# W_qkv loaded and split in eight pieces, the other weights moved behind the first steps

## What was changed

W_qkv comes in eight pieces of 512 columns, two loads each (one for each half of its rows), in the order 0, 6, 4, 1, 2, 3, 5, 7: first q columns, first v columns, first k columns, then the rest. Piece n is staged in the slot of q_operands that step n fills with q. ScalarE makes the high parts of four pieces ahead of the first step and of four more at the ends of segments (0, 0) (its start), (1, 3), (2, 3), (3, 3); VectorE makes the low parts of the first four, GpSimd those of the last four, for which ScalarE also writes the scaled float32 values back. The zeroing of q_operands and the load of the bias rows are cut into eight, one for each slot, each behind its piece. A projection in the first iteration waits for its piece alone. The loads of the small weights are issued in step 2 and those of W_out in steps 3 and 4, behind the copies of k and q of that step; ScalarE splits them at the ends of segments (4, 3), (5, 3) and (6, 3), with copies back, and GpSimd makes their low parts before its first work of the pipeline. GpSimd's zeroing of k_hi_aug now waits until the first layernorm is done.

```diff
 X_LOAD = 1
+W_COLS = 512
+W_ORDER = (0, 6, 4, 1, 2, 3, 5, 7)
+DVE_PARTS = 4
+W_AT = {(0, 0): 4, (1, 3): 5, (2, 3): 6, (3, 3): 7}
+SMALL_AT, WO_AT = (4, 3), {(5, 3): 0, (6, 3): 1}
 ST1_AT = {(4 + t, 2): t for t in range(T)}
...
         block = ctx.enter_context(nc.Block())
+        def staged_w(c, part):
+            slot = qab[:, c, W_ORDER[part], :, :]
+            return slot.rearrange("p a b -> p (a b)").bitcast(F32)
+        def w_cols(part):
+            return slice(W_ORDER[part] * W_COLS, (W_ORDER[part] + 1) * W_COLS)
+        def w_low_done(part):
+            return (w_lo, part + 1) if part < DVE_PARTS else (w_lo_pool, part - DVE_PARTS + 1)
         def at(count):
...
             sp.sem_inc(y_out, FREE)
-            stage = [qa, qb]
             sp.dma_start(xt[:, :, :], x_src(0)).then_inc(x_in, 16)
             sp.dma_start(ident[:, :], ident_d).then_inc(ident_in, 16)
-            for c in range(DC):
-                sp.dma_start(stage[c][:, :, :, :].rearrange("p a b c -> p (a b c)").bitcast(F32),
-                             w_qkv[c * P:(c + 1) * P, :]).then_inc(w_in[c], 16)
-            for half in range(2):
+            for part in range(len(W_ORDER)):
+                for c in range(DC):
+                    sp.dma_start(staged_w(c, part), w_qkv[c * P:(c + 1) * P, w_cols(part)]).then_inc(w_in[part], 16)
+                if part == DVE_PARTS - 1:
+                    sp.dma_start(causal[:, :], causal_d).then_inc(const_in, 16)
+                    sp.dma_start(ident_b[:, :], ident_b_d).then_inc(const_in, 16)
+                    sp.dma_start(b1c[:, :], b1).then_inc(const_in, 16)
+                    sp.dma_start(b2b[:, :], b2.rearrange("(o d) -> o d", o=1).to_broadcast([P, D])).then_inc(const_in, 16)
+            def load_small():
+                small = p_hi[:, :, :, :].rearrange("p a b c -> p (a b c)").bitcast(F32)
+                for r in range(2):
+                    rows = slice(r * RANK, (r + 1) * RANK)
+                    sp.dma_start(small[rows, 0:FF], v1).then_inc(small_in, 16)
...
+            def load_wo(half):
                 sp.dma_start(staged_wo[half],
-                             w_out[half * KV // 2 * P:(half + 1) * KV // 2 * P, :].rearrange("(c p) n -> p c n", p=P)).then_inc(w_in[2], 16)
...
-            sp.wait_ge(zeroed, 1)
-            sp.wait_ge(k_rows, 2)
-            sp.dma_start(qb[AUG0:AUG0 + AUG, :, :, :].rearrange("p a b c -> p (a b c)"), q_aug).then_inc(qaug_in, 16)
+                             w_out[half * KV // 2 * P:(half + 1) * KV // 2 * P, :].rearrange("(c p) n -> p c n", p=P)).then_inc(wo_in[half], 16)
+            def first_use(r):
+                sp.wait_ge(*w_low_done(W_ORDER.index(r)))
+                sp.wait_ge(zeroed, W_ORDER.index(r) + 1)
+                sp.dma_start(qb[AUG0:AUG0 + AUG, r, :, :].rearrange("p b c -> p (b c)"),
+                             q_aug[:, r * 2 * S:(r + 1) * 2 * S]).then_inc(qaug_in[r], 16)
             def body(i, mode):
...
                     g = i * KV + s
+                    if mode == FIRST and s == 1:
+                        sp.wait_ge(k_rows, 2)
                     if mode in (FIRST, MID):
...
                         r = s % RING
+                        if mode == FIRST and s < RING:
+                            first_use(r)
                         if s % 2 == 0 and SEG * (i * KV + s - 7) > 0:
...
                         sp.dma_start(xacc[:, t, :], x_src(i.value())[:, t, :]).then_inc(xres_in[t], 16)
+                    if mode == FIRST and s == 2:
+                        load_small()
+                    if mode == FIRST and s in (3, 4):
+                        load_wo(s - 3)
                     if s == X_LOAD and mode in (FIRST, MID):
...
             proj_free = {PROJ["x", pair]: (lo_ln1, pair + 1) for pair in range(2)}
-            pe.wait_ge(split_done, 3)
             def body(i, mode):
...
                         pe.wait_ge(qdup_in[r], at(Q_DMAS * 16 * use))
+                        if mode == FIRST and s - 2 < RING:
+                            pe.wait_ge(qaug_in[r], 16)
                         if s % 2 == 0:
...
                     last.then_inc(pe_av, 1)
+                def weights(part):
+                    if mode == FIRST:
+                        pe.wait_ge(*w_low_done(W_ORDER.index(part)))
                 def project(bank, col, semaphore):
+                    weights(col // W_COLS)
                     for c in range(DC):
...
                     col = QD + KD + half * 512
+                    weights(col // W_COLS)
                     for c in range(DC):
...
                         pe.wait_ge(k_rows, 2)
-                        pe.wait_ge(qaug_in, 16)
                     if mode == FIRST and s == 6:
...
                         pe.wait_ge(set_done, 1)
+                    if mode == FIRST and s == OUT_LAG:
+                        pe.wait_ge(wo_lo, 2)
                     for n in range(SEG):
...
                 return nc.scalar.activation(out_ap, in_ap, ACT.Copy, scale=scale)
-            for c, stage in enumerate((qa, qb)):
-                act.wait_ge(w_in[c], 16)
-                src = stage[:, :, :, :].rearrange("p a b c -> p (a b c)").bitcast(F32)
-                copy(wqkv[0][:, c, :], src, W_SCALE).then_inc(split_hi, 1)
+            def high_w(part):
+                act.wait_ge(w_in[part], 16 * DC)
+                for c in range(DC):
+                    last = copy(wqkv[0][:, c, w_cols(part)], staged_w(c, part), W_SCALE)
+                    if part >= DVE_PARTS:
+                        last = copy(staged_w(c, part), staged_w(c, part), W_SCALE)
+                last.then_inc(w_hi, 1)
+            for part in range(DVE_PARTS):
+                high_w(part)
             def high_x(b, pair):
...
             high_x(0, 1)
-            act.wait_ge(w_in[2], 32)
-            for half in range(2):
-                last = copy(wo[0][:, half * KV // 2:(half + 1) * KV // 2, :], staged_wo[half], WO_SCALE)
-            last.then_inc(split_hi, 1)
...
-            act.wait_ge(const_in, 64)
+            def high_wo(half):
+                act.wait_ge(wo_in[half], 16)
+                copy(wo[0][:, half * KV // 2:(half + 1) * KV // 2, :], staged_wo[half], WO_SCALE)
+                copy(staged_wo[half], staged_wo[half], WO_SCALE).then_inc(wo_hi, 1)
+            def high_small():
+                act.wait_ge(small_in, 96)
+                small = p_hi[:, :, :, :].rearrange("p a b c -> p (a b c)").bitcast(F32)
+                for high, raw in ((v1s[0][:, :], small[:, 0:FF]),
...
+                    copy(high, raw, FFN_SCALE)
+                    last = copy(raw, raw, FFN_SCALE)
+                last.then_inc(small_hi, 1)
             def body(i, mode):
...
                         act.wait_ge(set_done, 1)
+                        act.wait_ge(const_in, 64)
                     for n in range(SEG):
+                        if mode == FIRST and (s, n) == (0, 0):
+                            high_w(W_AT[s, n])
                         if n == q_segment(s) + 1 and mode in (FIRST, MID):
...
                             copy(pp[0:RANK, t * P:(t + 1) * P], proj("p", t)[0:RANK, 0:P], 1.0 / FFN_SCALE).then_inc(hi_pp, 1)
+                        if mode == FIRST and s > 0:
+                            if (s, n) in W_AT:
+                                high_w(W_AT[s, n])
+                            if (s, n) == SMALL_AT:
+                                high_small()
+                            if (s, n) in WO_AT:
+                                high_wo(WO_AT[s, n])
             iterations("act", act, body)
...
                 nc.vector.tensor_scalar(veps[:, :], agg[:, :, 1], EPS, None, ALU.add).then_inc(ve1, 1)
+                low_w(0)
                 dve.wait_ge(rs1, 1)
...
                                             ALU.subtract, ALU.mult).then_inc(xn_done, 1)
+            def low_w(part):
+                dve.wait_ge(w_hi, part + 1)
+                for c in range(DC):
+                    last = low(wqkv[1][:, c, w_cols(part)], staged_w(c, part), wqkv[0][:, c, w_cols(part)], W_SCALE)
+                last.then_inc(w_lo, 1)
             dve.sem_inc(y_done, FREE)
             dve.sem_inc(lo_qf, FREE)
-            nc.vector.memset(nhalf[:, :], -0.5).then_inc(split_done, 1)
+            nc.vector.memset(nhalf[:, :], -0.5).then_inc(nhalf_set, 1)
             ln1_first()
-            for c, stage in enumerate((qa, qb)):
-                dve.wait_ge(split_hi, at(c + 1))
-                src = stage[:, :, :, :].rearrange("p a b c -> p (a b c)").bitcast(F32)
-                low(wqkv[1][:, c, :], src, wqkv[0][:, c, :], W_SCALE).then_inc(split_done, 1)
-            small = p_hi[:, :, :, :].rearrange("p a b c -> p (a b c)").bitcast(F32)
-            def split_rest(s):
-                if s < 4:
-                    if s == 0:
-                        dve.wait_ge(split_hi, 3)
-                    kv = slice(s * KV // 4, (s + 1) * KV // 4)
```

(86 more changed lines are left out.)

## The computation

```python
HIDDEN, NUM_Q_HEADS, KV_HEADS, HEAD_DIM = 256, 32, 16, 64    # W_qkv is 256 x 4096, W_out 2048 x 256
def attn(x, W_qkv, W_out):
    qkv = x @ W_qkv                                  # 2048 q columns, 1024 k, 1024 v
    ...
    scores = einsum('bhqd,bhkd->bhqk', q, k) / 8 + slopes * (key - query)
    attn = softmax(where(causal, scores, -inf))
    return (attn @ v).reshape(B, S, Q_DIM) @ W_out
def ffn(x, U1, V1, b1, U2, V2, b2):                  # rank 64, 1024 wide
    return gelu(x @ U1 @ V1 + b1) @ U2 @ V2 + b2
x = x + attn(layernorm(x), W_qkv, W_out)
x = x + ffn(layernorm(x), U1, V1, b1, U2, V2, b2)    # x is 16 x 512 x 256, float32
```

## Baseline

| | |
|---|---|
| median of three runs | 2795.6 us (2795.47 to 2796.94) |
| profiled execution: time, span | 2801.86 us, 2800.1 us |
| busy, share of the span | PE 96%, ACT 78%, DVE 71%, POOL 71% |
| granted TensorE clock, mean | 0.989 of full speed |
| chain that ended last, by engine | PE 71%, ACT 10%, issue 7%, POOL 6%, DMA 3%, DVE 2% |
| first matmul of the first step | 26.34 us into the span |

### Profiler output for the unedited kernel

How to read it: one execution, slowest core, us unless ns; L and a number is a source line. 1 busy time by engine, 2 the same in 40 slices (tenths; PEclk the granted TensorE clock), 3 DMA queues, 4 the chain that set the end, 5 groups by cost and what they waited for, 6 DMA issues and landing times.

```text
span 2800.1 us, 83228 instructions
## 1 busy us (share of the span) xinstructions
PE 2679.7 (96%) x31112; PEld 1836.7 (66%) x31112; DVE 1992.2 (71%) x6795; ACT 2172.2 (78%) x3892; POOL 1999.2 (71%) x1816
## 2 busy tenths in 40 slices
PE   4999999999999999999999999999999999999986
PEld 1577666666666667666676766667666666666663
DVE  6667677676777767677776777767677776776753
ACT  3777878778787887878878788887878878788783
POOL 1677777777777777777777777777777777777784
PEclk9999999999999999999999999999999999999997
DMA  6445444444444444444454444544454454544421
GB/s 170 93 101 94 94 94 93 89 100 88 97 93 95 96 88 98 91 101 90 92 100 87 97 94 96 94 90 96 94 97 90 92 98 87 99 92 94 93 50 31
DMA packets 486951, 260.76 MB, mean 93 GB/s; under 512 B 309770, under 2 KB 484874, under 8 KB 486282
## 3 DMA queue, kind: packets, MB, share of 16 engines
q1 hardware_dynamic: 486548, 255.43, 44.2%
HBM read 27.73 MB, written 8.39 MB: 13 GB/s over the span
## 4 chain that ended last, share of the span: by engine, by line
PE 71%; ACT 10%; issue 7%; POOL 6%; DMA 3%; DVE 2%; SPq 1%; ACTq 0%; POOLq 0%; DVEq 0%
PE proj L486 33%; PE scores L486 18%; PE o_acc L486 12%; PE max_scores L486 7%; POOL p_lo L1164 4%; ACT p_f L785 3%; ACT p_hi L744 2%; ACT L785 2%; ACT h_f L877 2%; DMA o_t<-o_hi_lo 2%; POOL h_lo L1194 1%; DVE xn_t_lo L904 1%; DMA q_operands<-neg_max_t_lo 1%; PE proj L639 1%; ACT xn_t_hi L744 1%
## 5 line engine op out<-in xcount | busy, mean ns | idle before, releaser
L1164 POOL TENSOR_TENSOR p_lo<-p_f,p_hi 128x512 f16<-128x512 f32 x1280 | 1481.3, 1170 | 743.7 <-ACT p_hi L744 742.7
L977 DVE CUSTOM_DVE_ANT_0 max_scores<-max_scores,causal 128x512 f32<-128x512 f32 (+3 forms) x2048 | 969.4, 507 | 289.2 <-PE max_scores L486 279.5
L785 ACT ACTIVATE p_f<-scores 128x512 f32<-128x512 f32 x1280 | 754.4, 589 | 156.1 <-PE scores L486 140.8
L744 ACT ACTIVATE p_hi<-p_f 128x512 f16<-128x512 f32 x1280 | 800.2, 625 | 14.2
L486 PE MATMUL scores<-q_operands,k_lo_hi 128*128 128x512 f16 (+3 forms) x2048 | 614.7, 300 | 22.3 <-ACT p_f L785 17.8
L486 PE MATMUL scores<-q_operands,k_hi_aug 128*128 128x512 f16 (+3 forms) x2048 | 586.8, 299 | 0.0
L486 PE MATMUL o_acc<-v_hi_one,p_lo 128*128 128x65 f16 x5120 | 518.1, 194 | 11.8 <-POOL p_lo L1164 10.9
L486 PE MATMUL o_acc<-v_hi_one,p_hi 128*128 128x65 f16 x5120 | 517.9, 194 | 0.0
L486 PE MATMUL o_acc<-v_lo,p_hi 128*128 128x64 f16 x5120 | 517.3, 193 | 0.0
L486 PE MATMUL max_scores<-k_hi_aug,q_operands 96*128 96x512 f16 (+3 forms) x2048 | 491.2, 301 | 14.6 <-DVE row_max L977 10.2
L486 PEld LDWEIGHTS o_acc<-v_hi_one,p_lo 128*128 128x128 f16 x5120 | 471.6, 98 | 46.3 <-POOL p_lo L1164 27.7
(11 more groups left out here) (126 smaller groups left out, 4293.7 us busy)
## 6 DMA issues: line engine op xcount, KB each, us to landing
q_operands<-q_pair_hi SPq DMA_DIRECT2D x512, 128.0 KB, 2.5
q_operands<-q_pair_lo SPq DMA_DIRECT2D x512, 64.0 KB, 2.1
k_hi_aug<-k_pair_hi SPq DMA_DIRECT2D x256, 64.0 KB, 2.0
k_lo_hi<-k_pair_hi SPq DMA_DIRECT2D x256, 64.0 KB, 2.0
k_lo_hi<-k_pair_lo SPq DMA_DIRECT2D x256, 64.0 KB, 2.0
x_rows<-in_L_attn_inputs SPq DMA_DIRECT2D x17, 512.0 KB, 4.1
x_acc<-in_L_attn_inputs SPq DMA_DIRECT2D x64, 128.0 KB, 2.4
out<-x_rows SPq DMA_DIRECT2D x16, 512.0 KB, 3.2
```

Source lines behind the costliest of these rows:

```text
L744: return nc.scalar.activation(out_ap, in_ap, ACT.Copy, scale=scale)
L785: nc.scalar.activation(p_f[:, k % 3, :], score_bank[k % 2][:, :], ACT.Exp).then_inc(exp_done, 1)
L977: last = nc.vector.tensor_tensor_reduce(out=bank, in0=bank, in1=causal[:, (T - 1 - qt) * P:S], scale=1.0, scalar=-3e38, op0=ALU.add, op1=A ...
L1164: nc.gpsimd.tensor_tensor(p_lo[:, slot, n, :], p_f[:, k % 3, :], p_hi[:, slot, n, :], ALU.subtract).then_inc(lo_p, 1)
```

## Forecast, written ahead of the run

The prediction took the kernel's own opening as the only bound where the change acts, with TensorE full from about 90 us; -13 - 3 + 4 = -12 us gave 2783.6 us, and it predicted 2783.5 us, between 2777 and 2790.

## Measured

The edit hardly moved the run time (-0.39%).

| | before | after |
|---|---|---|
| median of six runs each | 2797.88 us | 2787.41 us |
| lowest and highest | 2795.47, 2801.49 us | 2785.07, 2788.98 us |
| span of the profiled execution | 2800.1 us | 2785.8 us |
| first projection | 26.34 us | 14.47 us |
| first row maxima | 42.74 us | 28.78 us |

The last four rows are read in the profiled executions, the first three of them as start times in us into the span. The ratio is 0.9961, with a 95% interval of 0.9948 to 0.9974 (7.3 to 14.5 us): 10.5 us faster by the medians. The two profiled spans lie 14.3 us apart, but the profiled execution of the kernel before, 2801.86 us, was longer than all six of its runs; so the medians are compared. The opening up to the first row maxima became 13.96 us shorter, and the stretch between them and the first scores 2.99 us longer, which makes the first scores 10.97 us earlier.

What follows compares the result with a forecast made beforehand.

Steps and rivals of the forecast that it cites:

- The first projection at about 15 us, the first q copy at about 17.5 us, the first maxima 13 us earlier: In the opening: first projection 11 us earlier than 26.34 us, q copy before at 30.90 us, row maxima before at 42.74 us.
- The normalisations shorten, since GpSimd no longer zeroes beside them: In the opening's layernorm on VectorE: its 6.21 us for four row tiles should shorten; no size was given.
- Whatever the opening gives up comes off the end nearly one for one: Whole kernel: with TensorE full from about 90 us on, time saved in the opening shortens the total almost equally.
- VectorE loses its splits, worth 3 us: At step ends after the opening: VectorE loses splits of 1.22 us, worth 3 us where it is busiest.
- W_out's loads stand ahead of copies of k and q, about 2 us: In the DMA queue: W_out's loads stand ahead of copies of k and q, adding about 2 us.
- GpSimd's first low part of p comes late, about 2 us more: Just before the first exponentials: GpSimd splits W_out for some 9 us, so its first low part of p adds about 2 us.
- The forecast way to the other side: Late GpSimd splits and loads queued ahead of k and q delay first scores over 16 us; kernel ends at 2800 us.

## Review

### Why the prediction was right, and which of its terms were not

The kernel was predicted at 2783.5 us, 12 us faster than the 2795.6 us that three runs had given, and took 2787.41 us against 2797.88 us, the median of six runs: 10.5 us faster. The size came out well in part by luck: of the terms of the sum one was much too small and one was wrong, and their errors have opposite signs.

**The main cause of the 10.5 us: the first row maxima are multiplied 14 us earlier, and it takes both halves of the change.** With the pieces undone and the other weights still deferred, the first projection went back from 14.47 to 26.22 us and the kernel took 0.9995 of the time before (0.9986 to 1.0004). With the pieces kept and the other weights loaded and split at the front again, the first projection stayed early (14.79 us), but ScalarE stood 13.65 us before W_out, the first q copy ran at 36.38 us instead of 17.25 us, and the kernel was slower than before, 1.0026 (1.0017 to 1.0036). Only together are they worth 0.9961. Part of the loss in the last run is the order of its loads: W_out's were issued from 17.22 us on, against 2.79 us before. Of the second half of the change it is the splits' place on ScalarE that counts: with the loads at the front but the splits late, the first q copy ran at 17.51 us and the gain was kept, 0.9951 (0.9939 to 0.9964).

**"The first projection at about 15 us, the first q copy at about 17.5 us, the first maxima 13 us earlier."** It held: 14.47 us, 17.25 us, and 13.96 us. It was worked out piece by piece along the chain: landing, ScalarE's copy, VectorE's subtraction, normalisation, transposes, projection.

**"The normalisations shorten, since GpSimd no longer zeroes beside them."** It held: 6.21 us became 1.38 us. With GpSimd's zeroing put back beside them, and nothing else changed, they took 4.01 us, one of the four 2758 ns, ending with the zeroing, where each takes 409 ns alone. The Trainium skill says in "SBUF — State Buffer", section "SBUF: two separate sides", that VectorE and GpSimd share a port pair which one of them holds for a whole instruction while the other fully blocks; VectorE takes it in a 2-port perf mode, or with two SBUF inputs, and the latter meets only a GpSimd instruction that reads SBUF. By that rule a blocked instruction should last until GpSimd's ends, and this trace agrees: it ran from 10.82 us to 13.58 us, and the zeroing ended at 13.43 us. The trace also agrees for two SBUF inputs: VectorE's scalar_tensor_tensor beside the zeroing, which writes only, kept its 1.29 us for two. That tensor_scalar ran in a 2-port mode is not seen in a trace.

**"Whatever the opening gives up comes off the end nearly one for one."** It held here: the first scores are 10.97 us earlier and the median of the runs 10.5 us shorter (7.3 to 14.5 us), and TensorE is full from about 80 us on. As a rule it is only rough. With the loads of W_out and the small weights left out, the first scores came 14.2 us earlier than before the change and the time fell by 18.5 us (14.6 to 22.7 us); with these loads issued at the front it was 8.7 us and 13.7 us (10.1 to 17.1 us). Why these totals gained more stays open.

**"VectorE loses its splits, worth 3 us."** Nearly right, but hidden in the result. Two kernels that load no weights in steps 2 to 4, both at a granted clock of 0.90 there, show it: with the low parts made by VectorE the stretch from the first row maxima to the first scores took 36.13 us, with them made by GpSimd 33.60 us. That is 2.5 us, of the 5.4 us that VectorE works less there; TensorE's waits for its row maxima fell from 7.3 to 5.6 us. The two kernels differ also in ScalarE's splits, which lie inside the stretch only in the second; leaving them out moved it by 0.2 us.

**"W_out's loads stand ahead of copies of k and q, about 2 us."** The path was right and this term mis-sized: the loads cost 4.1 us, and up to 5.5 us with a lower clock of TensorE. With the loads of W_out and the small weights left out, the same stretch took 33.60 us instead of 39.06 us. Two things were missed. The small weights' loads are not in the term at all: six loads, each 0.6 us or more of the issuing queue, sit between a k that is ready and its copies (3.71 us of waiting for k before step 4, none without the loads, where 0.83 us of waiting for row maxima is left). And behind a transfer of 1024 KB the copies of k land after 2.7 to 3.8 us instead of 2.0 us (4.23 us of waiting before step 6, 3.08 us without). The rest goes with TensorE's clock: it was granted 0.76 on average in the change's stretch and 0.90 without the loads. The kernel with GpSimd's zeroing moved back has the same loads and waits for k (3.54 and 4.46 us), but was granted 0.90, and took 37.74 us: 4.1 us more than without the loads. So 1.3 us of the 5.5 us go with the clock, and that the loads bring the clock down is not shown. How much is the small loads' and how much W_out's was not tried.

**"GpSimd's first low part of p comes late, about 2 us more."** This term was wrong: it cost nothing. In the timeline of the change (the first two lines) and of the kernel before:

```profile
68.62 4.06 POOL L1232 TENSOR_TENSOR wo_lo<-o_t,wo_hi 128x2048 f16<-128x2048 f32 x1 [4.33 <-ACT o_t L787]
73.26 2.27 POOL L1238 TENSOR_TENSOR p_lo<-p_f,p_hi 128x512 f16<-128x512 f32 x2 [0.57 <-ACT p_hi L787]
```

```profile
84.26 2.27 POOL L1164 TENSOR_TENSOR p_lo<-p_f,p_hi 128x512 f16<-128x512 f32 x2 [55.59 <-ACT p_hi L744]
```

GpSimd's split of the second half of W_out ran from 68.62 to 72.68 us and the first low part of p started at 73.26 us, when ScalarE had its high part ready: 5.4 us behind the first scores, as before the change (78.81 and 84.26 us). Leaving out all splits of these weights moved neither that stretch (33.43 against 33.60 us) nor the total (0.9930 against 0.9934). The work fitted the time in which the first high part is made anyway.

The sum as measured up to the first scores: -14.0 us up to the first row maxima, -2.5 us for VectorE, +5.5 us for the loads with the clock, 0 for GpSimd: -11.0 us. The two errors, 3.5 us too little and 2 us too much, largely cancelled, and most of what they left went against the 1 us more that the opening gave up. That is luck; the term for GpSimd was given a price though its work ends before the first high part of p is there.

**The forecast way to the other side** was that late loads and splits hold the first scores back by over 16 us. The loads do so, by a third of that at most (5.5 us); the splits do not. Issuing the same loads right behind W_qkv instead did not avoid it: the stretch to the first scores fell by 2.3 us, but the first row maxima came 4.6 us later, behind a wait of 6.12 us for k copies that stood behind W_out, and the total was 0.9951 (0.9939 to 0.9964), not to be told from the change.

What stays open: why the first piece of W_qkv is ready at 6.9 us in some executions and at up to 8.7 us in others, with the same instructions ahead of it, and whether the 2.5 us that the zeroing beside the normalisations costs at the first scores ever reach the end, which the runs do not resolve; and what lowers TensorE's clock in one execution and not in the other behind equal waits for k.

### What to carry to other kernels

A prologue that loads and converts whole weights is worth cutting by the order of first use, but only if every engine on the way to the first result is cleared: here the pieces alone lost 0.26% and moving the other weights' loads and splits alone gained nothing, while both together gained 0.39%. Price a load that is moved into a running pipeline by what stands behind it in its queue, in issue time (here about 0.6 us for each DMA, for 64 KB as for 1024 KB) as well as in bytes. Neither of the two places tried here was free: look for one where no copy on the critical path follows within some microseconds. Gains ahead of a stretch in which the bottleneck engine is full come off the end about one for one, and should be checked there.

### What the runs showed of the hardware

A zeroing by GpSimd that writes only two partitions for 3.5 us stopped a tensor_scalar of VectorE on float32 in SBUF until it was over (2758 ns instead of 409 ns), while scalar_tensor_tensor with a float16 result ran beside the same zeroing at its usual speed (1.29 us for two). So beside this zeroing the kind of VectorE's instruction decided whether it was held up. The blocked instruction shows as busy in the profile, not as waiting, so in the kernel before the four looked like 1.6 us of work each.

Copies of k of 64 KB landed after 2.0 us in the median and after 2.7 to 4.6 us with 1024 KB loads ahead of them. The issue of such a load took 0.6 us in steps 3 and 4, but 4.90 us right behind the loads of W_qkv and the small weights.

Waits of TensorE of nearly the same length (3.71 and 3.54 us) were followed by a fall to a granted clock of 0.50 within 1.5 us in one execution, and by 4.8 us at full clock in the other.
